# First attention of a two-layer gated block, written out group by group instead of with a loop on the engines

### What does this kernel compute?

```python
x = x + tanh(g_xattn[0]) * L0_xattn(ctx_1024, layernorm(x), ...)   # here: 16 heads of 64, keys from ctx and x
x = x + tanh(g_ffn[0]) * L0_ffn(layernorm(x), ...)                 # top 2 of 8 experts
x = x + tanh(g_xattn[1]) * L1_xattn(layernorm(x), ctx_1024, ...)   # 16 heads of 8
x = x + tanh(g_ffn[1]) * L1_ffn(layernorm(x), ...)                 # top 2 of 8 experts

# L0_xattn, per batch
q = l @ Wq;  k, v = split(concat([x_img, l]) @ Wkv)
w = softmax(einsum('bhqd,bhkd->bhqk', q, k) / 8)
out = einsum('bhqk,bhkd->bhqd', w, v) @ Wo
```

### Which lines change?

All groups from -2 to 39 are written out for every engine; the loop is gone, and every count and index is a constant. The work, its order within an engine, and the semaphores are the same.

```diff
-    LEAD = 3
-
     def over_groups(engine, steps):
 
-        for g in range(-2, 4 * LEAD):
-            steps(g, g % 2, g % 4, g // 4)
-        with engine.Fori(LEAD, NG // 4 - 1) as it:
-            for v in range(4):
-                steps(4 * it + v, v % 2, v, it)
-        for g in range(NG - 4, NG + 8):
+        for g in range(-2, NG + 8):
             steps(g, g % 2, g % 4, g // 4)
```

### What did one profiled run look like?

The page is one execution under the profiler, slowest core; times in us unless marked ns, Lnnn a source line. Parts: engine busy times, 40 slices in busy tenths (PEclk is TensorE's granted clock), DMA queues, the critical chain, the costliest instruction groups (busy, mean ns, idle before and its releaser), DMA issues. The chain is left out here.

```text
span 2195.0 us, 47797 instructions
## 1 busy us (share of the span) xinstructions
PE 1847.5 (84%) x14121; PEld 1699.7 (77%) x14121; DVE 1430.1 (65%) x3575; ACT 1519.9 (69%) x4582; POOL 1119.1 (51%) x1258
## 2 busy tenths in 40 slices
PE   2699999999999999999169998169999999639990
PEld 2599999999999999998069998147777777539990
DVE  3677778788787878787334443447777777537772
ACT  1488888888787878887058886157776776427770
POOL 2233334546363545545646555434366666647774
PEclk9699999999999999999589999579999999769995
DMA  9999910000000000000167774900000000148877
GB/s 198 174 169 163 163 30 8 15 6 17 2 20 4 17 6 12 10 10 12 33 216 229 228 228 125 247 28 1 1 21 21 20 20 21 35 124 256 251 231 232
DMA packets 197923, 197.72 MB, mean 90 GB/s; under 512 B 17887, under 2 KB 168822, under 8 KB 197569
## 3 DMA queue, kind: packets, MB, share of 16 engines
q1 hardware_dynamic: 163264, 152.72, 29.9%
q0 software_dynamic: 17664, 33.88, 4.6%
q10 hardware_dynamic: 16768, 8.39, 1.7%
HBM read 119.68 MB, written 81.28 MB: 92 GB/s over the span
## 5 line engine op out<-in xcount | busy, mean ns | idle before, releaser
L1218 POOL TENSOR_TENSOR a_probs<-a_exps,a_rsums 128x512 f32<-128x512 f32 x256 | 266.5, 1041 | 405.2 <-DVE a_rsums L1116 399.2
L1089 ACT ACTIVATE a_exps<-a_p_scores,a_negmax 128x128 f32<-128x128 f32 x1024 | 364.8, 378 | 1.8 <-DVE a_negmax L1120 1.8
L420 POOL DMA_INDIRECT rows_dram<-a_r_payload,a_r_slots x256 | 256.9, 1003 | 80.5 <-issue 55.4
L974 PE MATMUL a_p_scores<-a_kvT,a_queries 128*128 128x128 f32 x2048 | 273.1, 277 | 0.0
L974 PEld LDWEIGHTS a_p_scores<-a_kvT,a_queries 128*128 128x128 f32 x2048 | 254.0, 193 | 0.0
L1125 DVE TENSOR_TENSOR a_probsT_lo<-a_p_probsT,a_probsT_hi 128x512 fp32r<-128x512 f32 x256 | 177.2, 692 | 77.0 <-ACT a_probsT_hi L1074 75.5
L2035 POOL TENSOR_TENSOR a_key_heads<-a_keys,a_head_mask 128x512 f32<-128x512 f32 x128 | 133.1, 1040 | 182.7 <-PE a_p_scores L1843 170.1
L1089 ACT ACTIVATION_READ_ACCUMULATOR a_exps<-a_p_scores,a_negmax 128x1 f32 x1024 | 221.1, 216 | 0.0
L1120 DVE TENSOR_REDUCE a_negmax<-a_p_scores 128x4 f32<-128x512 f32 x256 | 174.8, 683 | 57.5 <-PE a_p_scores L974 51.8
L1074 ACT CAST a_probsT_hi<-a_p_probsT 128x512 fp32r<-128x512 f32 x256 | 151.4, 591 | 82.2 <-PE a_p_probsT L983 81.5
L1618 POOL DMA_INDIRECT pairs_dram<-m0x_result,m0x_targets x142 | 146.8, 1034 | 118.1 <-ACT m0x_result L1567 63.6
(11 more groups left out here) (322 smaller groups left out, 5664.6 us busy)
## 6 DMA issues: line engine op xcount, KB each, us to landing
m0x_weights<-m_weights_dram SPq DMA_DIRECT2D x71, 514.0 KB
rows_dram<-a_blank SPq DMA_DIRECT2D x64, 520.0 KB, 11.7
m1x_weights<-m_weights_dram SPq DMA_DIRECT2D x71, 384.0 KB
m0x_rows<-rows_dram SPq DMA_DIRECT2D x71, 130.0 KB
m1x_rows<-rows_dram SPq DMA_DIRECT2D x71, 130.0 KB
m0c_pairs<-pairs_dram SPq DMA_DIRECT2D x32, 256.0 KB, 4.9
m1c_pairs<-pairs_dram SPq DMA_DIRECT2D x32, 256.0 KB, 6.1
ctx_sb<-in_ctx_dram ACTq DMA_DIRECT2D x8, 512.0 KB
```

The costliest lines, as they stand in the source:

```text
L420: pool.indirect_dma_start(out=self.rows_dram, out_offset=bass.IndirectOffsetOnAxis(ap=self.slots(h)[:, t, k:k + 1], axis=0), in_=self.payl ...
L974: last = nc.tensor.matmul(p_scores[u % 2][:, i, :], queries[:, 4 * half + i, b, :, :], kvT[j][:, b, :, :], start=True, stop=True)
L1089: last = nc.scalar.activation(exps[u % 2][:, i, :], p_scores[u % 2][:, i, :], ACT.Exp, bias=negmax[u % 2][:, i:i + 1], accum_out=sums[u % ...
L1218: nc.gpsimd.tensor_tensor(probs[us % 2][:], exps[us % 2][:], rsums[us % 2][:].unsqueeze(2).broadcast_to([P, 4, P]), ALU.mult).then_inc(pro ...
```

### How fast was the old version?

| what | value |
| --- | --- |
| three timed runs | 2190.12, 2190.86, 2193.24 us |
| profiled execution, its own time | 2196.78 us |
| span of the profile | 2195.0 us |
| instructions | 47797 |
| TensorE matmul, weight load busy | 1847.5 us (84%), 1699.7 us (77%) |
| VectorE, ScalarE, GpSimd busy | 1430.1 (65%), 1519.9 (69%), 1119.1 us (51%) |
| first and last copy of a projection (one per group) start | 139.3 us, 1041.0 us |

### What was predicted before the run?

The prediction took TensorE to set the pace in the first attention; removing three jumps back saves 4.2 + 4.3 + 3 = 11.5 us, with added code fetch at nothing, giving 2179.4 us, range 2175 to 2185.

### What happened to the run time?

Run time stayed within half a per cent, down by 0.45%.

| | before | after |
| --- | --- | --- |
| median of 20 runs | 2195.86 us (2186.64 to 2201.64) | 2185.54 us (2180.97 to 2191.85) |
| ratio | | 0.9955, 95% interval 0.9947 to 0.9964 |
| span of the profile | 2195.0 us | 2182.0 us |
| first to last copy of a projection | 139.3 to 1041.0 us: 901.7 us | 140.1 to 1028.8 us: 888.7 us |
| span less that stretch | 1293.3 us | 1293.3 us |

The ratio is worth 9.9 us of the 2195.86 (interval 7.9 to 11.6). In the two traces the difference is 13.0 us, and all of it lies between the first and the last copy of a projection; the rest of the span takes the same time in these two (in the four traces of the experiments it takes 1293.4 to 1297.3 us).

What follows compares the result with a forecast made beforehand.

Steps and rivals of the forecast that it cites:

- the only idle time of an otherwise full TensorE: First attention, 150 to 1030 us: 5.6 us in three pieces, about 122 us apart, read as the loop's jumps back.
- the register arithmetic: In the first attention's loop: it goes with the change, but was hidden behind a busy TensorE.
- the same sum: First attention's three jumps taken out: 4.2 + 4.3 + 3 = 11.5 us, on the path.
- the three jumps: Loop over groups 12 to 27: first 4.2 us, last 4.3 us, middle priced at 3 us; good to about 2 us.
- The count: First and last jumps: 63 matmuls where 97 fit, 78 where 113 would, at 8.07 per us; 4.2 and 4.3 us.
- TensorE's return to full clock: After the first jump: restart at granted clock 0.50 (1.2 GHz), back at the full level only after 560 us.
- twelve groups of code to fetch: Code added by writing out the first attention's loop; priced at nothing, since groups before the loop ran without a pause.
- late fetching: Twelve added groups each pause 3.8 us like a jump: 34 us slower, 2225 us; chance of slower 0.04.

Runs made afterwards that it cites:

- run 16: Not a run label: the words come from "TensorE had run 16 matmuls of 8 columns", the work before each pause, which took 1.85 us.

### Why the direction was right and the time a little too low

**The cause.** The gain is TensorE's own jump back at the end of the loop body, three times. With only TensorE looping, and every other engine written out, the kernel took 2193.18 us against 2194.82 us before (ratio 0.9991), and three pauses of TensorE by its own issue, 4.6 us, were in the trace. With TensorE written out and the three other engines looping it took 2184.41 us (ratio 0.9951), and its stretch of the first attention was 888.7 us, the changed kernel's own figure, against 901.7 us before. The forecast read the only idle time of an otherwise full TensorE as the jumps back, and that held.

**What makes the pause.** In the kernel before, TensorE's branch instruction at the end of the body lasts 3.4 to 3.9 us the three times that it goes back, and 0.08 us the last time, when it leaves the loop. The same holds with TensorE alone looping (3.3 to 3.4 us) and with one jump (3.7 us). In all seven cases the matmuls already handed out kept TensorE busy for 2.0 us of the branch, and the next matmul started 0.2 us after its end. So the pauses of 1.5 to 2.1 us are what is left of the branch. Four loops of one pass each, whose branches never go back (0.07 to 0.08 us each), had a stretch of 888.6 us and no such pause.

**Registers cost nothing that shows.** The forecast priced the register arithmetic at nothing, hidden behind a busy TensorE. With the loop and its registers on VectorE, ScalarE and GpSimd alone the stretch was 888.7 us, as in the changed kernel. With two passes of eight groups, which keep the registers of all four engines, it was 890.7 us, and the one pause of TensorE accounts for 1.9 of these 2.0 us more.

**The other engines' jumps cost nothing.** VectorE pauses longer at its jump than TensorE, 9.8 us in three pieces against 5.6 us. It did so as well with TensorE written out, and TensorE did not wait at any of its jumps: at the first one the probabilities needed next were ready 0.5 us before TensorE came to them, and its one wait in the stretch, 0.4 us near the end, is in the changed kernel too.

**The step that failed first: the starting level.** The forecast of 2179.4 us, range 2175 to 2185 us, took 11.5 us from 2190.86 us, the median of three runs, and treated that start as exact. Over 20 runs the kernel before stands at 2195.86 us (2186.64 to 2201.64), 5.0 us higher. Those are 5.0 of the 6.1 us by which 2185.54 us misses the forecast. From 2195.86 us the same sum ends at 2184.4 us, 1.1 us from the measured time. The three runs are the second, third and fourth lowest of the 20; why they were low is not shown. The profiled execution of the kernel before took 2196.78 us, 6 us above their median, and was the sign that three runs within 3 us did not show the spread.

**The size of the gain: too high for the timed runs, too low for the trace.** The forecast priced the three jumps at 4.2, 3 and 4.3 us, the first and the last by counting matmuls that were missing. The timed runs gained 9.9 us, with 7.9 to 11.6 us as the interval, so 11.5 us lies at its edge. In the profiled executions, by idle time and granted clock, the jumps cost 4.9, 3.2 and 4.9 us, together the 13.0 us by which the traces differ. The count errs because it takes one rate for all stretches, 8.07 matmuls per us, while matmuls differ in length: in the changed kernel the 12 us around the first jump hold 106, not the 97 assumed, and the 43 missing at that rate come to 4.9 us. It also put TensorE's return to full clock behind 560 us; in windows of 2 us it is at 1.00 from 559 us on, which changes nothing in the sum.

Part of the distance between 13.0 and 9.9 us is which executions were profiled: the one before took 0.9 us more than its median of 20, the changed one 1.4 us less. Another part may be the clock. Of the jump's cost the pause came at each jump seen, but the low clock did not: it fell at all three in the kernel before, with TensorE alone looping at two of three, with one jump at none. For the other runs only the mean clock of the whole span is on record, 0.919 to 0.925 before (17 runs) and 0.922 to 0.927 after. Two traces whose attention ran at full clock have means of 0.923 and 0.927, so this mean does not tell how often the clock falls at a jump, and the rest of the distance stays open.

**More code to fetch: the other way round.** The forecast held that writing the groups out adds twelve groups of code to fetch, and named late fetching as the way to be slower. Nothing paused, and the fetching fell. The queues of kind "instruction" from 150 to 1020 us (transfers, MB, share), first in the kernel before:

```profile
q8 instruction: 63, 1.03, 0.5%
q14 instruction: 64, 0.52, 0.2%
```

and in the changed kernel:

```profile
q8 instruction: 56, 0.92, 0.5%
q14 instruction: 49, 0.40, 0.2%
```

A loop's body was thus fetched anew on each pass, and something more on top. With only TensorE looping the two queues had 63 and 49 transfers, with only the others looping 56 and 64: the first queue is TensorE's, and its loop cost it 7 transfers. With one jump of TensorE, and nearly all of the loop's register instructions, there were 3 more than in the changed kernel; from both, an estimate is 2 transfers per jump and one for the registers. In each of the seven branches of TensorE that went back, a transfer of 16 KB on its queue started 0.9 to 1.3 us after the branch did.

The Trainium skill says in "Runtime: NRT & Kernel Launch", section "Instruction fetch mechanics", that instructions are prefetched in sequence, and that a taken branch out of what is resident forces a fetch before execution can go on. The traces agree as far as they go: TensorE's branch takes 3.3 to 3.9 us when it goes back, with a transfer inside that time, and 0.07 to 0.08 us when it does not. How much of the branch is the fetch, and how much another part of the jump, was not separated.

### What carries over to other kernels?

This loop cost at its jump back, not in its registers, and only on the engine that had no slack. Look for idle pieces released by "issue" that come once a pass, on the engine that sets the pace, and read the duration of the branch in the view of the loop's line; then write out (or give a longer body to) that engine's program alone. On an otherwise full TensorE, price such a jump by its idle time at the least, 1.5 to 2.1 us here, and by idle time plus time at a low granted clock at the most, up to 4.9 us here, since the clock does not fall each time. Take the starting level of a forecast from more than three runs, or widen the range by their spread.

### What did the runs show of the hardware?

- A branch of TensorE that went back lasted 3.3 to 3.9 us in its sequencer (seven cases), one that did not 0.07 to 0.08 us. Matmuls handed out before covered 2.0 us of it, and TensorE stood still for 1.5 to 2.1 us. VectorE stood still for 3.1 to 3.4 us at each of its jumps seen.
- After such a pause the granted clock fell to 0.50 (1.2 GHz) in some cases and not in others: it stayed at 1.00 behind pauses of 1.93 us (two passes of eight groups) and 1.49 us (TensorE alone looping), and fell behind one of 1.53 us in that same execution. Before each of these pauses TensorE had run 16 matmuls of 8 columns, for 1.85 us. The length of the pause alone doesn't decide it; what does was not found.
- Loops fetched more instructions than the written-out code: 127 transfers against 105 in the stretch.
